# A routed transformer layer on one core: routing and combination rebuilt on straight code, the additions of a tile's parts on DVE

## The diff under test

In attention, the hardware loops become straight code. A unit's operations are listed by name at fixed places (`ROUTE_AT`): 34 on DVE instead of 63. The inverse root is taken by ACT as exp(-0.5 ln(var + eps)), top 6 is taken from the logits ahead of the softmax, the running counts are added by TensorE into the ranks, and the six copies of a row are made by a DMA. Both transposes share one PSUM bank, so a unit has three TensorE turns instead of four. Semaphore instructions of their own (`wait_apart`) are gone. Tiles are routed from the last to the first, and the first unit of a batch takes its rows from SBUF.

In the expert stage the units of the last batch start every 36 slots, from before the first, and overlap. The middle result goes straight into `out`. Tiles are combined in twelve groups of two; DVE makes all additions, one to a slot, and an accumulating DMA adds the result to `out`.

```diff
-TURNS = (11, 12, 13, 16)
+TURNS = (6, 8, 12)
-def wait_apart(eng, sem, value, passed):
-    eng.wait_ge(sem, value)
-    eng.sem_inc(passed, 1)
...
+    def spread_rows(self, sp, u, t):
+
+        if t == 0:
+            sp.wait_ge(self.step, self.after(u, "top"))
+        sp.wait_ge(self.sent, (u * 12 + 6 * t + 1) * DMA)
+        src = self.rows[:, t].unsqueeze(1).to_broadcast([P, TOPK, self.D])
+        sp.dma_start(self.copies[:, :, 0:self.D], src).then_inc(self.spread, DMA)
...
-            pool.tensor_copy(self.copies[:, :, 0:self.D], self.rows[:, t].unsqueeze(1).to_broadcast([P, TOPK, self.D])).then_inc(self.packed, 1)
...
+        if n in (0, 6):
+            pool.wait_ge(self.spread, (u * TG + n // 6 + 1) * DMA)
+            pool.wait_ge(self.packed, u * 3 + 2 + n // 6)
...
+        act.activation(self.var[:], self.mv[:, :, 1], ACT.Ln, bias=self.eps[:]).then_inc(self.root, 1)
+        act.wait_ge(self.root, u * 4 + 2 * k - 1)
+        act.activation(self.rstd[:], self.var[:], ACT.Exp, scale=-0.5).then_inc(self.root, 1)
...
+    ROUTE_AT = {(0, 2): ("stats1a",), (0, 3): ("stats1b",), (0, 4): ("mean1",), (1, 2): ("shift1",), (2, 3): ("res",), (3, 1): ("stats2a",),
+                (3, 3): ("stats2b",), (4, 1): ("mean2",), (5, 1): ("shift2",), (9, 0): ("top",), (9, 3): ("idx",), (10, 1): ("hit0",),
+                (10, 3): ("hit1",), (11, 1): ("chosen",), (11, 4): ("rsum",), (12, 1): ("weight",), (13, 1): ("later",), (13, 3): ("over0",),
...
-                with eng.Fori(0, quads - 1) as i:
+                for i in range(quads - 1):
...
-            with eng.Fori(1, batches - 1) as b:
+            for b in range(1, batches - 1):
...
-        UNIT = [14 + 34 * n for n in range(units)]
-        GROUP = [72, 110, 150, 168, 186, 204]
+        UNIT = [-2 + 36 * n for n in range(units)]
+        TURN_AT = (21, 23, 27)
+        SPREAD_AT = (33, 40)
+        WORDS_AT = (34, 41)
+        PAIR = [68 + 12 * g for g in range(12)]
...
-                        half = y6[:, s, 0:3].rearrange("p k d -> p (k d)")
-                        pool.tensor_tensor(half, half, y6[:, s, 3:6].rearrange("p k d -> p (k d)"), ALU.add).then_inc(half_ok, 1)
...
+            def sums(c, q, gap):
+
+                a = total[:, c // 2 % 2, c % 2]
+                if gap == 1 and 0 <= q < 3:
+                    if q == 0:
+                        dve.wait_ge(y6_in[c % 2], (c // 2 + 1) * DMA)
+                    k = y6[:, c % 2, q]
+                    dve.tensor_tensor(k, k, y6[:, c % 2, 3 + q], ALU.add).then_inc(added, 1)
+                if (q, gap) == (3, 1):
...
+                    dve.tensor_tensor(a, y6[:, c % 2, 0], y6[:, c % 2, 1], ALU.add).then_inc(summed, 1)
+                if (q, gap) == (4, 1):
...
+                    dve.tensor_tensor(a, a, y6[:, c % 2, 2], ALU.add).then_inc(summed, 1)
...
+                        pool.dma_start(out_d[2 * g:2 * g + 2].rearrange("t p d -> p t d"), total[:, g % 2], accum_op=ALU.add).then_inc(out_done, DMA)
```

More of the change, by code:

```diff
@@ L25 @@
 ROW = 259
-TURNS = (11, 12, 13, 16)
+TURNS = (6, 8, 12)
 PASSES = ((0, 0), (0, 1), (1, 0))
-def wait_apart(eng, sem, value, passed):
-    eng.wait_ge(sem, value)
-    eng.sem_inc(passed, 1)
 class Route:
-    STEPS = 63
-    SLOW = ((22, 27), {23: (0, 1), 24: (2, 3), 25: (4, 5), 28: (6, 7), 29: (8, 9), 30: (10, 11)}, 31)
-    FAST = ((22, 30), {23 + n: (n,) for n in range(6)} | {31 + n: (6 + n,) for n in range(6)}, 36)
+    HEAD = ("stats1a", "stats1b", "mean1", "shift1", "res", "stats2a", "stats2b", "mean2", "shift2")
+    TAIL = ("top", "idx", "hit0", "hit1", "chosen", "rsum", "weight", "later", "over0", "over1", "place", "need", "before", "more",
+            "start", "base", "taken", "shift", "room", "laters", "overs", "placed", "here", "picked", "slotf")
+    NEAR = HEAD + TAIL
+    FAR = sum(((name,) if name[:4] != "mean" else (name, "var" + name[4:], "bits" + name[4:], "guess" + name[4:]) + tuple(r + name[4:] for r in
+              ("square_0_", "times_0_", "better_0_", "square_1_", "times_1_", "better_1_", "square_2_", "times_2_", "better_2_")) for name in HEAD), ()) + TAIL
     def __init__(self, nc, ctx, consts, x_d, acc_d, x1_d, xs_d, mark_d):
@@ L62, in __init__ @@
         E = consts["eid"].shape[1]
-        self.D, self.E, self.C, self.pages = D, E, D // P, xs_d.shape[0] // P
+        self.D, self.E, self.C, self.pages, self.tiles = D, E, D // P, xs_d.shape[0] // P, x_d.shape[2]
+        self.units = self.tiles // TG
+        self.near = (x_d.shape[0] - 1) * self.units
         self.upper = sb("upper", [P, P])
@@ L117, in __init__, with after, tiles_of @@
         self.sent = sem("sent")
+        self.ready = sem("r_ready")
+    def after(self, u, name):
+        if u < self.near:
+            return u * len(self.NEAR) + self.NEAR.index(name) + 1
+        return self.near * len(self.NEAR) + (u - self.near) * len(self.FAR) + self.FAR.index(name) + 1
+    def tiles_of(self, u):
+        first = self.tiles - TG * (u % self.units + 1)
+        return slice(first, first + TG)
     def constants(self, sp):
@@ L123, in constants, with unit_load @@
             sp.dma_start(dst[:], src).then_inc(self.const_in, DMA)
[L124 to L135, removed]
+    def unit_load(self, sp, u, src=None):
+        if u:
+            sp.wait_ge(self.spread, u * TG * DMA)
+        sp.dma_start(self.rows[:], self.acc_d[u // self.units][:, self.tiles_of(u)] if src is None else src).then_inc(self.rows_in, DMA)
+        if u:
+            sp.wait_ge(self.x1_out, u * DMA)
+            sp.wait_ge(self.step, self.after(u - 1, "stats2b"))
+        sp.dma_start(self.res[:], self.x_d[u // self.units][:, self.tiles_of(u)]).then_inc(self.rows_in, DMA)
@@ new lines, in unit_store @@
+    def unit_store(self, sp, u):
+        sp.wait_ge(self.step, self.after(u, "res"))
+        sp.dma_start(self.x1_d[u // self.units][:, self.tiles_of(u)], self.res[:]).then_inc(self.x1_out, DMA)
+    def spread_rows(self, sp, u, t):
[4 more added lines that the diff above has]
+        sp.dma_start(self.copies[:, :, 0:self.D], src).then_inc(self.spread, DMA)
@@ L166, in act, with pool_slots @@
[L166 to L175, removed]
+    def pool_slots(self, pool, u):
+        pool.wait_ge(self.step, self.after(u, "slotf"))
+        pool.tensor_copy(self.slot[:], self.slotf[:]).then_inc(self.packed, 1)
@@ new lines, in pool_words, with pool_send @@
+    def pool_words(self, pool, u, t):
+        copies = self.copies
+        if t:
+            pool.wait_ge(self.sent, (u * 12 + 6 + 1) * DMA)
+        pool.tensor_copy(copies[:, :, self.D].bitcast(I32), self.dest[:, t])
+        pool.tensor_copy(copies[:, :, self.D + 1].bitcast(U32), self.idx[:, t, 0:TOPK])
+        pool.tensor_copy(copies[:, :, self.D + 2], self.top[:, t, 0:TOPK]).then_inc(self.packed, 1)
+    def pool_send(self, pool, u, n):
+        if u == 0 and n == 0:
+            pool.wait_ge(self.blank_in, 8 * DMA)
+        if n in (0, 6):
+            pool.wait_ge(self.spread, (u * TG + n // 6 + 1) * DMA)
+            pool.wait_ge(self.packed, u * 3 + 2 + n // 6)
+        at = bass.IndirectOffsetOnAxis(ap=self.slot[:, n // 6, n % 6:n % 6 + 1], axis=0)
+        pool.indirect_dma_start(self.xs_d, at, self.copies[:, n % 6], None).then_inc(self.sent, DMA)
@@ new lines, in pool_move, with act_root @@
+    def pool_move(self, pool, u):
+        pool.wait_ge(self.packed, u * 3 + 3)
+        by = -TG * P * TOPK if (u + 1) % self.units else (2 * self.tiles - TG) * P * TOPK
+        pool.tensor_scalar(self.dest[:], self.dest[:], float(by), 0.0, ALU.add, ALU.add).then_inc(self.moved, 1)
+        pool.wait_ge(self.moved, u + 1)
+    def act_root(self, act, u, k):
+        act.wait_ge(self.step, self.after(u, f"mean{k}"))
+        if u == 0 and k == 1:
+            act.wait_ge(self.ready, 1)
+        act.activation(self.var[:], self.mv[:, :, 1], ACT.Ln, bias=self.eps[:]).then_inc(self.root, 1)
+        act.wait_ge(self.root, u * 4 + 2 * k - 1)
+        act.activation(self.rstd[:], self.var[:], ACT.Exp, scale=-0.5).then_inc(self.root, 1)
@@ new lines, in act_apply, with act_soft @@
+    def act_apply(self, act, u, k):
+        act.wait_ge(self.step, self.after(u, f"shift{k}"))
+        src = self.rows if k == 1 else self.res
+        for t in range(TG):
+            act.activation(self.rows[:, t], src[:, t], ACT.Identity, bias=self.nb[:, t:t + 1], scale=self.rstd[:, t:t + 1]).then_inc(self.applied, 1)
+    def act_soft(self, act, u):
+        act.wait_ge(self.step, self.after(u, "idx"))
+        act.activation(self.least[:], self.top[:, :, 0], ACT.Identity, scale=-1.0).then_inc(self.soft, 1)
+        act.wait_ge(self.soft, 2 * u + 1)
+        for t in range(TG):
+            act.activation(self.lg[:, t], self.lg[:, t], ACT.Exp, bias=self.least[:, t:t + 1], accum_out=self.sums[:, t:t + 1])
+        for t in range(TG):
+            last = act.activation(self.top[:, t], self.top[:, t], ACT.Exp, bias=self.least[:, t:t + 1])
+        last.then_inc(self.soft, 1)
@@ L198, in turn @@
```

(201 more changed lines are left out.)

618 lines of the change are left out of this document (230 added, 388 removed).

## What the kernel has to compute

```python
x = x + layernorm(attention(layernorm(x)))      # causal, 16 heads, biases

# experts
h = layernorm(x)
scores = softmax(h @ gate_w.T)                   # 16 experts
topk_w, topk_idx = top_k(scores, 6)
cw = zeros(T, 16).at[arange(T)[:, None], topk_idx].add(topk_w)
y = sum(cw[:, e:e+1] * (silu(h @ w_gate[e].T) * (h @ w_up[e].T)) @ w_down[e].T for e in range(16))
x = x + layernorm(y)
```

## Where the time went without the edit

| | before |
|---|---|
| time, median of 3 | 2828.14 us |
| profiled execution, its own time | 2829.61 us |
| its span in the trace | 2827.7 us |
| TensorE busy (matmul) | 2498.3 us, 88% |
| DVE / ACT / POOL busy | 1898.8 (67%) / 1472.5 (52%) / 1219.6 us (43%) |
| granted TensorE clock, mean | 0.963 |
| instructions | 59075 |

### Its profile

The page is one execution under the profiler, slowest core; times in us unless marked ns, Lnnn a source line. Parts: engine busy times, 40 slices in busy tenths (PEclk is TensorE's granted clock), DMA queues, the critical chain, the costliest instruction groups (busy, mean ns, idle before and its releaser), DMA issues. The chain is left out here.

```text
span 2827.7 us, 59075 instructions
## 1 busy us (share of the span) xinstructions
PE 2498.3 (88%) x16960; PEld 2290.1 (81%) x16960; DVE 1898.8 (67%) x5343; ACT 1472.5 (52%) x3560; POOL 1219.6 (43%) x1478
## 2 busy tenths in 40 slices
PE   6999999899999988999998989999986998888882
PEld 6999998888888887888887888888876887887872
DVE  5666777676777767777777676777776655464444
ACT  4555555455555545455555455555554664554542
POOL 3333333234444343435253525352535456556553
PEclk9999999999999999999999999999998999999996
DMA  5232220201010102101010111010106445445454
GB/s 204 70 124 68 68 79 5 83 13 54 16 54 25 41 16 95 40 26 46 20 46 20 40 56 47 20 47 20 50 9 183 138 142 176 147 146 172 159 184 164
DMA packets 144429, 220.06 MB, mean 78 GB/s; under 512 B 48352, under 2 KB 105072, under 8 KB 143088
## 3 DMA queue, kind: packets, MB, share of 16 engines
q1 hardware_dynamic: 124112, 161.36, 18.4%
q0 software_dynamic: 20000, 54.86, 5.2%
HBM read 148.73 MB, written 97.12 MB: 87 GB/s over the span
## 5 line engine op out<-in xcount | busy, mean ns | idle before, releaser
L682 POOL TENSOR_SCALAR prob<-prob,rtotal 128x1024 f32<-128x1024 f32 (+7 forms) x512 | 383.0, 748 | 1206.6 <-DVE rtotal L865 1204.5
L914 DVE TENSOR_TENSOR pTl<-ps_t,pTh 128x512 fp32r<-128x512 f32 (+3 forms) x768 | 414.1, 552 | 138.9 <-ACT pTh L790 124.7
L743 ACT ACTIVATE prob<-ps_s,least 128x1024 f32<-128x1024 f32 (+7 forms) x512 | 378.0, 738 | 207.7 <-DVE least L860 206.8
L1052 PE MATMUL ps_t<-ident,prob 128*128 128x128 f32 x2304 | 360.0, 283 | 87.3 <-POOL prob L682 51.3
L860 DVE CUSTOM_DVE_ANT_0 ps_s<-ps_s,mask 128x1024 f32<-128x1024 f32 (+7 forms) x512 | 388.5, 759 | 33.9 <-PE ps_s L1003 29.6
L790 ACT ACTIVATE pTh<-ps_t 128x512 fp32r<-128x512 f32 (+3 forms) x768 | 348.3, 489 | 105.8 <-PE ps_t L1052 105.1
L1052 PEld LDWEIGHTS ps_t<-ident,prob 128*128 128x128 f32 x2304 | 263.7, 144 | 148.8 <-DVE pTl L914 69.3
L1015 PE MATMUL ps_w<-pTh,vh 128*128 128x256 f32 (+1 forms) x1280 | 357.2, 279 | 21.2 <-DVE pTl L914 20.6
L1015 PE MATMUL ps_w<-pTh,vl 128*128 128x256 f32 (+1 forms) x1280 | 361.7, 283 | 0.0
L1015 PE MATMUL ps_w<-pTl,vh 128*128 128x256 f32 (+1 forms) x1280 | 360.6, 282 | 0.0
L1358 POOL DMA_INDIRECT parts<-y,tags x224 | 222.9, 995 | 237.3 <-ACT y L1420 210.4
(11 more groups left out here) (206 smaller groups left out, 6328.7 us busy)
## 6 DMA issues: line engine op xcount, KB each, us to landing
sorted<-in_blank SPq DMA_DIRECT2D x8, 3626.0 KB, 14.4
xs<-sorted SPq DMA_DIRECT2D x224, 128.0 KB
shared<-parts SPq DMA_DIRECT2D x24, 768.0 KB
w_raw<-in_wqk SPq DMA_DIRECT2D x64, 256.0 KB, 3.6
wv_raw<-in_wv SPq DMA_DIRECT2D x32, 256.0 KB, 3.1
wo_raw<-in_wo SPq DMA_DIRECT2D x32, 256.0 KB, 2.8
late<-parts SPq DMA_DIRECT2D x8, 768.0 KB, 11.2
shared<-in_wgu SPq DMA_DIRECT2D x16, 352.0 KB, 3.4
```

The source lines that it names most:

```text
L682: pool.tensor_scalar(e, e, rtotal[:, r % 4:r % 4 + 1], 1.0, ALU.mult, ALU.mult).then_inc(prob_ok, 1)
L743: act.activation(probs(r, nb * n).rearrange("p (b n) -> p b n", b=nb), ps_s[:, r % 2, 0:nb, 0:n], ACT.Exp, bias=least[:, r % 4:r % 4 + 1], ...
L914: dve.tensor_tensor(lo, src, hi.bitcast(F32), ALU.subtract).then_inc(tr_lo, 1)
L1052: last = pe.transpose(ps_t[:, u % 2, i * P:(i + 1) * P], probs(s, (QT - s) * P)[:, kt * P:(kt + 1) * P], ident[:])
```

## Expected

The prediction took TensorE, busy 88% of the span, to bound both stages that the change touches. From 2828 us it took 60 us for attention and 40 us for the experts: 2728 us, range 2675 to 2785.

## Measured

New time over old: 0.9474, so faster.

| | before | after |
|---|---|---|
| time, median | 2829.30 us (2822.97 to 2835.24) | 2680.05 us (2679.91 to 2681.78) |
| ratio to before, 95% interval | | 0.9474 [0.9453, 0.9495] |
| profiled execution: own time / span | 2829.61 / 2827.7 us | 2681.78 / 2679.6 us |
| TensorE busy | 2498.3 us, 88% | 2460.7 us, 92% |
| DVE / ACT / POOL busy, us | 1898.8 / 1472.5 / 1219.6 | 1805.2 / 1489.2 / 1135.4 |

The kernel became 149 us faster. To say where, the span is cut at events that both kernels have: the stores of a batch's attention result (`projected`) and the last scatter of a page's result (`parts`). These are the store rows of the changed kernel, which answer to the earlier trace rows; columns as there.

A forecast was written before the change was run, and what follows sets the result against it.

The forecast's parts named there:

- the experts' 40 us: Expert stage: with the additions on DVE, TensorE's 55.2 us wait for DVE's e_xTl disappears; 40 us taken as gained.
- Routing costs 42 us a batch, and half of it comes back, 60 us in all.: Attention: routing costs about 42 us a batch, 127 us in all, of which 60 us were taken as gained.
- the price of a batch without routing: Attention, first batch: starting its projections about 27 us in and storing at 524.6 us, it costs some 497 us.
- The wait for the chosen experts, 26 us, should go nearly whole.: Attention: the chosen experts are computed a step ahead of their matmul, so TensorE's 26 us wait should go nearly whole.
- POOL loses the copies of the rows: Attention: a DMA makes the row copies instead of POOL, for whose normalisation TensorE waits 43.8 us; no separate gain given.
- the prediction's own way to the other side: Both stages: row copies, accumulating stores and late unit ends stall POOL and SyncE, DVE delays slots: 2845 us; slower 0.04.
- Nothing in the tail.: Tail, after the expert stage: no gain was counted, as DVE still adds there.

## Looking back

### Why the prediction held, and which of its steps missed

The main cause of the outcome: in the three batches of attention that carry the routing (the routed batches), TensorE stands still less. It was idle 147.7 us of them and is idle 63.1 us, and as its granted clock, in stretches of 2 us, is under 0.9 for some 20 us of them where it was some 100 us, 144 matmuls more take 29.4 us less; together 114.0 of the 149 us. Three things make that up. With the hardware loops of the kernel before written out as straight code and nothing else, these batches took 26.7 us less, with the separate semaphore instructions dropped as well another 34.7 us, and the remaining 52.6 us, which no run shows by itself, are left for the rebuilt routing. How the first two share their 61.4 us is less sure than the sum: the straight kernel was profiled in the slowest of its four executions, which lie 17 us apart. Of the routing's part, the place of one step decides most: with the chosen experts (the table of the experts that each token takes, made by DVE for a TensorE matmul) computed again just ahead of TensorE's need, the changed kernel's routed batches took 43.6 us more; with the six copies of each row made by POOL again they took 17.4 us more. (These two are measured singly and needn't add up.)

The forecast was 2728 us with a range of 2675 to 2785, and 2680 us came: the direction was clear, the size too small, near the range's lower end. That the range held is in part luck, as two errors offset each other: attention gave 67.4 us more than forecast, the experts' stage 27.9 us less. With the experts' 40 us in full the time would by estimate have been 2680 - 28 = 2652 us, below the range. Step by step:

- *Routing costs 42 us a batch, and half of it comes back, 60 us in all.* The direction was right, the term mis-sized: attention gave 127.4 us, 13.4 in the batch without routing and 114.0 in the others. The step that failed was to take the first batch as the price of a batch without routing that the change doesn't lower: it gained as well, and the routed ones gained more from the same removals. Straight code and dropped semaphore instructions alone gave 8.6 us up to the first store and 61.4 us in the routed batches. (The projections start at 24.4 us in the trace and not at about 27, so by its own way the routing would cost some 117 us and not 127.)
- *The wait for the chosen experts, 26 us, should go nearly whole.* It went whole. But its price was read as the waiting time. With the step late, 12 waits of 1.6 us (18.7 us) cost 43.6 us, because the same matmuls were busy 24.9 us longer: behind each of the twelve the granted clock fell to its lower level. The Trainium skill, page "TensorE: Matmul & The Clock Gate", section "What's actually happening", says that a clock gate, set by how busy the array has been of late, gives it half of its pulses or all; the trace agrees as far as it shows: after an idle 2.9 us in the kernel before, the granted clock was 0.56 and 0.58 in the next two stretches of 4 us, then 1.00.
- *POOL loses the copies of the rows, and TensorE's wait for POOL's normalisation of the probabilities shrinks.* Right in direction: 49.0 us in the routed batches before, 16.8 us after, and 32.9 us with the copies put back. But the row was misread in part: 17.7 of the 49.0 us stand at the ends of loops, where the profile names POOL and TensorE needed nothing of it (next point).
- *The hardware loops.* The prediction gave them no term, though their rows were there; written out alone they gave 3.8 us in the first batch and 26.7 us in the routed ones. In the kernel before, TensorE's branch back to the head of the loop over quads (four heads each) lasted 0.22 and 0.23 us in the batch without routing, but 3.29 to 3.78 us at each of six loop ends in the routed batches, and 3.53 us at the end of the loop over batches; a wait of 2.25 to 2.91 us stands at each of the seven. The profile puts it down to POOL's normalisation, but with the loops written out the same transposes ran before that normalisation began, and no wait of over 1 us stood there. The Trainium skill, page "Runtime: NRT & Kernel Launch", section "Instruction fetch mechanics", has a rule that fits: a taken branch to a target outside the part of the program at hand must wait until it is fetched. The trace has the duration and no cause; no run here tried whether the body of a routed quad is too long for it.
- *Among the experts 40 us, as DVE no longer stands behind POOL.* The step that failed is what comes next once that wait is gone. It did go (55.9 us of DVE's before, and TensorE's behind it fell from 55.2 to 3.8 us), yet the stage to the last page's scatter gave only 12.1 us. With POOL's additions put back it was 12.4 us longer, so that part of the change is worth about this much there. The rest went near where the prediction's own way to the other side pointed: SyncE issues in order and loads pages late, and TensorE waits 40.1 us for them (5.9 us before). At four units (two tiles of 128 tokens, routed together) SyncE stands some 18 us for POOL's sends of the first tile, and some 29 of the 40.1 us follow within 14 us; the rest follow its stops ahead of loads for the combination. The copies by DMA are not the cause by themselves: with POOL making them again SyncE stood behind POOL's copies, and TensorE still waited 37.2 us for pages. With pages loaded two slots earlier (a slot is the time of one page) that wait fell to 1.3 us and the kernel took 2665.5 us, 14.6 us less; not 40, as DVE then held TensorE for 33.8 us while it waited 27.0 us for the next unit's rows, loaded behind the same sends.
- *Nothing in the tail.* It gave 8.6 us (44.7 to 36.1 us). This was not taken apart by a run.

What stays open: how the 34.7 us for dropped semaphore instructions come about. The straight kernel issues 1972 instructions fewer without them; their records last 17 to 21 ns each in the median, so they cover some 34 to 41 us over three engines that work side by side. Whether it is their own time, the wait that they split off from the work behind it or the clock that the shorter waits spare was not separated.

### What to carry to other kernels

Where one engine is busy nine tenths of the time, price a wait of it by what follows as well: here 12 waits of 1.6 us took 43.6 us, and the place of one small step on another engine was worth most of what the rebuilt routing gave. Read the durations of branches on the busiest engine before loops are called free, and look at each loop end by itself: a wait there can be put down to an engine that only finished at the same time. When copies or loads move to another queue, look for what stands behind them in that queue's order: a wait for a late sender delays every transfer after it, and to load one kind of them earlier only shows the next.

### What was not expected of the hardware

- TensorE's taken branch back at one loop line lasted 0.22 to 0.23 us in the batch without routing and 3.29 to 3.78 us in the routed ones; on POOL, ACT and DVE the branches of that line took 40 to 74 ns throughout.
- Twelve waits of TensorE of 1.6 us each were followed, all twelve, by a fall of its granted clock to the lower level within some 3 us, and the same matmuls took 24.9 us longer.
- Instructions that do nothing but wait and count, of 17 to 21 ns each in the median, gave 34.7 us in the three routed batches when 1972 of them were dropped from the whole of the straight kernel.
